# A macaron block in bf16: weight sums before and after a tile's use, and the second output projection by feature halves

## What was changed

The sums of a weight tile are split. `sum_raw` makes blocks 2 and 3 from raw blocks, for tile m + 1 right after tile m has been used (and tile 0's after its first token half), so ahead of the tile's own use; `sum_used` makes block 6 and changes blocks 4 and 5 in place after it. The tile is saved in two transfers, blocks 0 to 3 after `sum_raw` and blocks 4 to 6 after `sum_used`, with a semaphore for each; SyncE issues the second part of tile m, then the first of tile m + 1. In the second output projection the order of groups changes from (chunk, half) to (half, chunk); `Wo` is laid out on the host so that a pair holds four feature rows of one half, so the first two pairs end after 8 groups, and their space is refilled then. VectorE's adds follow the new order.

```diff
@@ -151,11 +151,17 @@
 
+def wo_order(u):
+
+    if u:
+        return [(c, n) for n in range(2) for c in range(NC)]
+    return [(c, n) for c in range(NC) for n in range(2)]
+
+
 def wo_groups(s, u):
-    for c in range(NC):
-        for n in range(2):
-            yield ("wo", s, u, c, n)
-        if u == 0:
+    for c, n in wo_order(u):
+        yield ("wo", s, u, c, n)
+        if u == 0 and n:
             for cy in to_tokens(c):
...
@@ -242,7 +248,8 @@
                 for i in range(4):
-                    yield ("wo", s, u, i), ("wo", s, u, 0, 0), ("wo", s, u, NC - 1, 1)
+                    half = i // 2 if u else 0
+                    yield ("wo", s, u, i), ("wo", s, u, 0, half), ("wo", s, u, NC - 1, half if u else 1)
 
...
@@ -696,12 +708,22 @@
             kind, i = home(p)
-            if kind == "t":
-                sp.wait_ge(w_summed, p - NM + 1)
-                sp.dma_start(out=w_bf[kind][i], in_=blocks(p)).then_inc(w_saved[spot(p)], 16)
-            else:
-                sp.wait_ge(w_cast[spot(p)], cast_count(p))
-                sp.dma_start(out=w_bf[kind][i], in_=pair(p)).then_inc(w_saved[spot(p)], 16)
+            sp.wait_ge(w_cast[spot(p)], cast_count(p))
+            sp.dma_start(out=w_bf[kind][i], in_=pair(p)).then_inc(w_saved[spot(p)], 16)
+
+        def save_tile(f, hs, m, half):
+            p = ITEM_NO[("t", f, hs, m)]
+            a, b = ((0, 2 * D), (2 * D, 7 * 512))[half]
+            sp.wait_ge(w_summed[half], p - NM + 1)
+            sp.dma_start(out=w_bf["t"][home(p)[1]][:, a:b], in_=blocks(p)[:, a:b]).then_inc(w_saved[spot(p)], 16)
+
+        def save_tiles(f, hs, m):
+
+            if m == 0:
+                save_tile(f, hs, 0, 0)
+            save_tile(f, hs, m, 1)
+            if m + 1 < NM:
+                save_tile(f, hs, m + 1, 0)
 
...
@@ -711,13 +733,13 @@
                 for m in range(NM):
-                    save("t", 0, 1, m)
+                    save_tiles(0, 1, m)
                     if m in (4, 5, 7, 9):
                         put(1, (4, 5, 7, 9).index(m))
                     if m in (4, 6, 8, 10):
                         fetch(1, m // 2 - 2)
                 for m in range(NM):
-                    save("t", 1, 0, m)
+                    save_tiles(1, 0, m)
                     if m in (8, 10):
...
@@ -1022,21 +1044,22 @@
             p0 = ITEM_NO[("wo", s, u, 0)]
-            for p in range(p0, p0 + 4):
-                have(p)
-            for c in range(NC):
-                if c % 4 == 0:
+            for c, n in wo_order(u):
+                if c == 0:
+                    have(p0 + 2 * n)
+                    have(p0 + 2 * n + 1)
+                if c % 4 == 0 and (u == 0 or n == 0):
                     t.wait_ge(y2_set, y2_no(s, u, c // 4, KC - 1))
-                for n in range(2):
-                    group = ("wo", s, u, c, n)
-                    out = bank(*group)
-                    bank_free(GROUP_NO[group])
-                    for k in range(KC):
-                        mm = t.matmul(out, Y[u][:, T * k + 128 * c:T * k + 128 * (c + 1)],
-                                      wtile(p0 + k // 2, k % 2)[:, 512 * n:512 * (n + 1)],
-                                      start=(k == 0), stop=(k == KC - 1))
-                    mm.then_inc(psum_full, 1)
-                if u == 0:
+                group = ("wo", s, u, c, n)
+                out = bank(*group)
+                bank_free(GROUP_NO[group])
+                for k in range(KC):
+                    w = pair(p0 + 2 * n + k // 4)
+                    mm = t.matmul(out, Y[u][:, T * k + 128 * c:T * k + 128 * (c + 1)],
+                                  w[:, 512 * (k % 4):512 * (k % 4 + 1)],
+                                  start=(k == 0), stop=(k == KC - 1))
+                mm.then_inc(psum_full, 1)
+                if u == 0 and n:
                     for cy in to_tokens(c):
...
@@ -1242,6 +1265,9 @@
             refill("wo", s, u, 0)
+            if u:
+                a.wait_ge(psum_full, full("wo", s, u, 0, 1))
+                refill("wo", s, u, 2)
             if u == 0:
...
@@ -1385,15 +1411,21 @@
 
-        def sum_weights(p):
-
+        def sum_raw(f, hs, m):
+
+            p = ITEM_NO[("t", f, hs, m)]
             v.wait_ge(w_cast[spot(p)], cast_count(p))
             v.tensor_tensor(block(p, 2), block(p, 0), block(p, 1), ALU.add)
-            v.tensor_tensor(block(p, 3), block(p, 4), block(p, 1), ALU.add)
+            v.tensor_tensor(block(p, 3), block(p, 4), block(p, 1), ALU.add).then_inc(w_summed[0], 1)
+
+        def sum_used(f, hs, m):
+
+            p = ITEM_NO[("t", f, hs, m)]
             step(v.tensor_tensor(block(p, 6), block(p, 0), block(p, 5), ALU.add))
+            v.wait_ge(w_summed[0], p - NM + 1)
+            v.tensor_tensor(block(p, 4), block(p, 4), block(p, 0), ALU.subtract)
             after_step()
-            v.tensor_tensor(block(p, 4), block(p, 4), block(p, 0), ALU.subtract)
-            v.tensor_tensor(block(p, 5), block(p, 5), block(p, 1), ALU.subtract).then_inc(w_summed, 1)
+            v.tensor_tensor(block(p, 5), block(p, 5), block(p, 1), ALU.subtract).then_inc(w_summed[1], 1)
 
...
@@ -1508,11 +1540,15 @@
                 if g == 0:
+                    if m == 0 and (f, hs) != (0, 0):
+                        sum_raw(f, hs, 0)
                     continue
                 if (f, hs) == (1, 0) and m == NM - 1:
                     sum_h(f, hs, m // 2)
                 if (f, hs) != (0, 0):
-                    sum_weights(ITEM_NO[("t", f, hs, m)])
+                    sum_used(f, hs, m)
+                    if m + 1 < NM:
+                        sum_raw(f, hs, m + 1)
                 if (f, hs) == (1, 0) and m % 2 and m < NM - 1:
...
@@ -1742,11 +1778,10 @@
 
-        def wo_adds(s, u, c):
-            for n in range(2):
-                xc = X[u][:, D * c + 512 * n:D * c + 512 * (n + 1)]
-                v.wait_ge(psum_full, full("wo", s, u, c, n))
-                v.tensor_tensor(xc, xc, bank("wo", s, u, c, n), ALU.add).then_inc(wo_add, 1)
+        def wo_sum(s, u, c, n):
+            xc = X[u][:, D * c + 512 * n:D * c + 512 * (n + 1)]
+            v.wait_ge(psum_full, full("wo", s, u, c, n))
+            v.tensor_tensor(xc, xc, bank("wo", s, u, c, n), ALU.add).then_inc(wo_add, 1)
 
...
@@ -1771,15 +1807,15 @@
             gate_y(s, 1, 1)
-            for c in range(NC):
-                wo_adds(s, 1, c)
-                if c < 3:
-                    norm_step(6 * s + 4, 0, 3 + c)
-                if c == 3:
+            for i, (c, n) in enumerate(wo_order(1)):
+                wo_sum(s, 1, c, n)
+                if i in (1, 3, 5):
+                    norm_step(6 * s + 4, 0, 3 + i // 2)
+                if i == 7:
                     v.wait_ge(y_out, att_no(s, 1, KC - 1, 1))
-                    for i in range(5):
-                        sum_x(4 * s + 2, 6 * s + 4, 0, i)
-            v.wait_ge(wo_add, att_no(s, 1, NC - 1, 1))
+                    for q in range(5):
+                        sum_x(4 * s + 2, 6 * s + 4, 0, q)
+            v.wait_ge(wo_add, wo_no(s, 1, NC - 1, 1))
 
...
@@ -1818,14 +1854,14 @@
     wg = _tiles(np.asarray(L0_attn_Wg, np.float32))
-    wo = np.asarray(L0_attn_Wo, np.float32).T.reshape(4, 2, 128, D)
+    wo = np.asarray(L0_attn_Wo, np.float32).T.reshape(2, 4, 128, 2, 512)
     wd = np.asarray(L0_ffn_w_down, np.int32).T.reshape(2, NM // 2, 2, 128, 2, 512).transpose(0, 3, 2, 4, 1, 5)
     shared = dict(
         wgu=np.ascontiguousarray(np.concatenate(
             [gate[:, :, :512], up[:, :, 512:], up[:, :, :512], gate[:, :, 512:]], axis=2)),
         wvq=np.ascontiguousarray(np.stack([wv, wq], axis=2).reshape(8, 128, 2 * D)),
         wgt=np.ascontiguousarray(wg.reshape(4, 2, 128, D).transpose(0, 2, 1, 3).reshape(4, 128, 2 * D)),
-        wo=np.ascontiguousarray(wo.transpose(0, 2, 1, 3).reshape(4, 128, 2 * D)),
+        wo=np.ascontiguousarray(wo.transpose(3, 0, 2, 1, 4).reshape(4, 128, 2 * D)),
         wdown=np.ascontiguousarray(np.stack([wd[:, :, 0, 0], wd[:, :, 1, 1], wd[:, :, 1, 0], wd[:, :, 0, 1]],
...
```

More of the change, by code:

```diff
@@ L300, in saved_count @@
 def saved_count(p):
-    return 16 * sum(1 for q in CASTS if is_saved(q) and spot(q) == spot(p) and q <= p)
+    return 16 * sum(2 if ITEMS[q][0] == "t" else 1
+                    for q in CASTS if is_saved(q) and spot(q) == spot(p) and q <= p)
 LOAD_COUNT = {}
@@ L371, in att_no, with wo_no @@
     return ((s * 2 + u) * 8 + i) * 2 + j + 1
+def wo_no(s, u, c, n):
+    return (s * 2 + u) * 16 + wo_order(u).index((c, n)) + 1
 def pair_no(l, p):
@@ L509, in build_program @@
     xc_set = sem("xc_set")
-    w_summed = sem("w_summed")
+    w_summed = [sem(f"w_summed{i}") for i in range(2)]
     ffn_add = sem("ffn_add")
@@ L789, in bank_free @@
             else:
-                t.wait_ge(wo_add, att_no(a, b, i, j))
+                t.wait_ge(wo_add, wo_no(a, b, i, j))
         def have(p):
@@ L1544, in seed_free @@
                 assert kind == "wo"
```

(9 more changed lines are left out.)

## What the kernel has to compute

```python
def _L0_attn_ref(x, Wq, Wv, Wo, Wg, beta, ln_gamma, ln_beta):
    q = (x @ Wq.T).reshape(B, S, NHEAD, HEAD_DIM)
    v = (x @ Wv.T).reshape(B, S, NHEAD, HEAD_DIM)
    lam = jax.nn.sigmoid(beta).reshape(1, 1, NHEAD, 1)
    state = _ema_scan(lam, v)            # state[t] = lam * state[t-1] + v[t]
    y = (q * state).reshape(B, S, D_MODEL)
    mu = jnp.mean(y, axis=-1, keepdims=True)
    var = jnp.mean(jnp.square(y - mu), axis=-1, keepdims=True)
    y = (y - mu) * jax.lax.rsqrt(var + LN_EPS) * ln_gamma + ln_beta
    y = y * jax.nn.silu(x @ Wg.T)
    return y @ Wo.T

def _L0_ffn_ref(x, w_gate, w_up, w_down):
    wg, wu, wd = (w.astype(x.dtype) / 127.0 for w in (w_gate, w_up, w_down))   # int32 weights
    h = jax.nn.silu(jnp.einsum('bsd,hd->bsh', x, wg)) * jnp.einsum('bsd,hd->bsh', x, wu)
    return jnp.einsum('bsh,dh->bsd', h, wd)

# x (32, 2048, 1024) float32; weights 1024x1024 float32; FFN hidden 3072
x = x + 0.5 * _L0_ffn_ref(_layernorm(x), w_gate, w_up, w_down)
x = x + _L0_attn_ref(_layernorm(x), Wq, Wv, Wo, Wg, beta, ln_gamma, ln_beta)
x = x + 0.5 * _L0_ffn_ref(_layernorm(x), w_gate, w_up, w_down)
```

## The kernel as it stood

| | value |
|---|---|
| median of 3 runs | 4588.86 us (4582.28 to 4589.71) |
| profiled execution, its own time / span | 4583.31 / 4581.8 us |
| spans of the 8 cores | 4561.2 to 4581.8 us |
| TensorE (PE) busy | 4505.3 us (98%) |
| VectorE (DVE) / ScalarE (ACT) busy | 3225.5 (70%) / 1242.7 us (27%) |
| PE waits for cast weights (L852 <- RNG<-wgu), all | 25.3 us in 6 waits, longest 12.6 |
| the same from 160 to 400 us | 20.9 us in 4 waits |
| PE waits for loaded weights (L882 <- RNG<-wgu_b) | 9.5 us in 5 waits, longest 3.0 |
| of these at the start of FFN 2 in sequences 2, 3, 4 | 1.8, 2.1, 3.0 us |
| mean busy share of the DMA engines, 160:200, 200:225, 225:254, 296:330, 330:345 us | 0.59, 0.96, 0.93, 0.70, 1.08 |
| granted PE clock in the same stretches | 1.00, 1.00, 0.88, 1.00, 0.66 |

### One profiled run, no edit

The page is one execution under the profiler, slowest core; times in us unless marked ns, Lnnn a source line. Parts: engine busy times, 40 slices in busy tenths (PEclk is TensorE's granted clock), DMA queues, the critical chain, the costliest instruction groups (busy, mean ns, idle before and its releaser), DMA issues.

```text
span 4581.8 us, 70692 instructions; the slowest of 8 cores (4561.2 to 4581.8 us)
## 1 busy us (share of the span) xinstructions
PE 4505.3 (98%) x21528; PEld 2054.9 (45%) x21528; DVE 3225.5 (70%) x5581; ACT 1242.7 (27%) x2103; POOL 87.8 (2%) x138
## 2 busy tenths in 40 slices
PE   7989999999999999999999999999999999999999
PEld 3434444444444444444444444544444444444444
DVE  3556657777778775677877876677777777677765
ACT  2001133222222213322222221432222222232222
POOL 1000000000000000000000000000000000000000
PEclk9999999999999999999999999999999999999999
DMA  9667563566765541457575543255656554424654
GB/s 136 136 172 198 136 191 98 181 214 192 214 196 170 188 136 63 167 176 219 192 215 190 175 163 102 76 195 182 200 182 200 182 177 148 116 92 166 195 170 151
DMA packets 259628, 761.72 MB, mean 166 GB/s; under 512 B 21440, under 2 KB 115648, under 8 KB 259264
## 3 DMA queue, kind: packets, MB, share of 16 engines
q10 hardware_dynamic: 95472, 537.70, 34.4%
q1 hardware_dynamic: 132464, 132.46, 10.0%
q0 software_dynamic: 31328, 87.04, 9.8%
HBM read 687.39 MB, written 123.21 MB: 177 GB/s over the span
## 4 chain that ended last, share of the span: by engine, by line
PE 94%; DMA 4%; issue 1%; DVE 1%; SPq 0%; ACT 0%; ACTq 0%; POOL 0%; DVEq 0%; POOLq 0%
PE BANK L882 45%; PE BANK L929 23%; PE BANK L839 13%; PE BANK L1035 5%; PE BANK L852 4%; PE BANK L891 3%; DMA RNG<-wgu 1%; DMA RNG<-wgu_b 1%; DMA xb<-XSM 1%; PE BANK L830 1%; PE BANK L817 1%; DMA wgu_b<-RNG 0%; DMA X<-x 0%; SPq L677 0%; DVE BN L1285 0%
## 5 line engine op out<-in xcount | busy, mean ns | idle before, releaser
L882 PE MATMUL BANK<-XN,RNG 128*128 128x512 bf16 x5568 | 1321.7, 379 | 11.2 <-DMA RNG<-wgu_b 9.5
L882 PE MATMUL BANK<-R,RNG 128*128 128x512 bf16 x4176 | 1019.7, 379 | 2.7 <-ACT R L1126 0.4
L882 PEld LDWEIGHTS BANK<-XN,RNG 128*128 128x128 bf16 x5568 | 542.4, 98 | 677.1 <-issue 29.1
L839 PE MATMUL BANK<-XN,RNG 128*128 128x512 bf16 x3072 | 675.8, 380 | 2.1 <-ACT R L1231 2.1
L929 PE MATMUL BANK<-WD,H 128*128 128x512 bf16 x2784 | 635.6, 379 | 0.6 <-DVE H L1496 0.2
L882 PEld LDWEIGHTS BANK<-R,RNG 128*128 128x128 bf16 x4176 | 404.7, 98 | 508.8 <-issue 30.2
L929 PE MATMUL BANK<-WD,R 128*128 128x512 bf16 x2088 | 484.3, 379 | 2.0 <-DVE BANK L1597 1.1
L839 PEld LDWEIGHTS BANK<-XN,RNG 128*128 128x128 bf16 x3072 | 298.3, 98 | 350.9 <-issue 4.6
L1126 ACT ACTIVATE R<-BANK 128x512 f32<-128x512 f32 x348 | 207.7, 597 | 845.2 <-PE BANK L882 844.9
L929 PEld LDWEIGHTS BANK<-WD,H 128*128 128x128 bf16 x2784 | 270.0, 98 | 333.1 <-issue 13.9
L1552 DVE TENSOR_TENSOR BANK<-BANK,R 128x512 f32<-128x512 f32 x348 | 242.1, 696 | 178.1 <-PE BANK L882 170.9
(11 more groups left out here) (98 smaller groups left out, 3204.8 us busy)
## 6 DMA issues: line engine op xcount, KB each, us to landing
RNG<-wgu_b ACTq DMA_DIRECT2D x348, 896.0 KB, 6.0
WD<-wd_b ACTq DMA_DIRECT2D x196, 768.0 KB, 7.8
xb<-XSM SPq DMA_DIRECT2D x76, 512.0 KB, 3.7
XSM<-xb SPq DMA_DIRECT2D x304, 128.0 KB, 5.5
o<-X POOLq DMA_DIRECT2D x30, 1024.0 KB, 7.1
RNG<-wvq_b ACTq DMA_DIRECT2D x56, 512.0 KB, 3.5
wgu_b<-RNG SPq DMA_DIRECT2D x24, 896.0 KB, 8.9
RNG<-wgu POOLq DMA_DIRECT2D x36, 512.0 KB, 12.1
```

Source lines behind the costliest of these rows:

```text
L839: mm = t.matmul(out, w[:, 128 * k:128 * (k + 1)], XN[u][:, T * k + 512 * g:T * k + 512 * (g + 1)], start=(k == 0), stop=(k == KC - 1))
L882: mm = t.matmul(out, w[:, 128 * k:128 * (k + 1)], x, start=(k == 0 and j in FIRST), stop=(k == 3), skip_group_check=(j not in FIRST))
```

## Measured

New time over old: 0.995, so faster.

The kernel became faster: the ratio of the new time to the old is 0.995, with a 95% interval of 0.9934 to 0.9966, which on 4588.86 us is 23 us less (16 to 30). Executions in which one die ran at a lower clock are left out on both sides; the others took 4562.34, 4563.72 and 4565.61 us after the change, against 4582.28 to 4591.07 in four before. The slowest core's span in the profile fell from 4581.8 to 4562.2 us, 19.6 us.

The account below looks back on a forecast made before the run. TensorE, busy 98% of the span, was taken to set the pace, so only its stalls and slow running after them could be won: 12 + 8 = 20 us off 4588.9, predicted 4569 us, range 4557 to 4582.

Parts of the forecast that it names:

- the first term: Last tiles of FFN 0's second half and FFN 1's first: shorter ring stalls and less slow clock, gain 12 us.
- the second: Start of FFN 2: earlier weight load removes 8.9 us of waits, less 1 us for the order; counted as 8.
- The start of FFN 2: Each sequence's wait for late-issued weights: one load goes out some 13 us earlier, so all 8.9 us should vanish.
- The price of the halves: Second output projection: token chunk 4 wanted after 4 groups instead of 8, gating just in time; 1 us taken off.
- The weights' ring: Last tiles of FFN 0's second half and FFN 1's first: stalls of 20.9 us fall to some 11.
- The slow clock: Cold TensorE after the ring stalls costs some 6 us more; the change gives back 2 to 3.
- The other side: VectorE waits for casts, gating slips 2 to 3 us per sequence, weights gain nothing: 4600 us; slower given 0.04.

Follow-up runs that it names:

- the weights part alone: The changed kernel with the second output projection put back as before, split sums and two-part saves kept; ratio 0.996 (0.9926 to 0.9994).
- the late load: The whole change, but ring space of the first two output-weight pairs refilled only at the projection's end; 4578.18 us in one execution.

## Afterwards

### Why the prediction was right in its sum, and where a term was mis-sized

**The time.** The forecast was 4569 us, 20 us less, within 4557 to 4582; measured was a ratio of 0.995, 23 us less (16 to 30). The main cause is that TensorE, busy 98% of the span, stands idle less in two places, and each is faster by itself: with only the split sums and saves the ratio is 0.996 (0.9926 to 0.9994), with only the second output projection by feature halves 0.9961 (0.9936 to 0.9986). The mean core's span, median over all executions, falls by 11.2 us with the first alone, 12.0 us with the second alone, and 21.4 us with both (4575.7 to 4554.3).

Both mechanisms came as forecast. That the sum came so near is in part luck: on the slowest core of the profiles the first term was 12 us and measured 8.5, the second was 8 us and measured 10.6, and the two errors cancel.

**The start of FFN 2.** I expected the waits of 1.95, 1.8, 2.1 and 3.0 us to vanish, since the load of a weight tile goes out half a projection earlier: right, and shown. With the same order by halves but the load left at the projection's end, all four waits came back (first product stages of FFN 2 304.1 us in sum, against 300.7 before the change and 292.8 with it; 73.10 us each when nothing waits). I set this term at 8 us: 8.9 us of waits, less 1 us for the order's price. On the mean core it was 7.9 us. On the slowest core it was 10.6 us: its four stages lost 2.11, 1.96, 2.24 and 4.99 us above 73.10 before, and 0, 0, 0.71 and 0 after. The waits were priced as bare idle time, but the longest is followed by a slow clock, which was left out of this term. TensorE's timeline before, slowest core, start of FFN 2 in the fourth sequence:

```profile
4133.16 1.03 PE L882 MATMUL BANK<-XN,RNG 128*128 128x512 bf16 x4
4137.20 1.76 PE L882 MATMUL BANK<-XN,RNG 128*128 128x512 bf16 x4 [3.01 <-DMA RNG<-wgu_b]
```

And the windows before and behind that wait's end (the third number from the right is the granted clock):

```profile
4132.00:4137.00 5.00, 2.19 (x11) 0.71 (x8) 0.84 (x2) 1.19 (x2) 0.00 (x0) 1.00 0.94 284
4137.00:4142.00 5.00, 4.80 (x15) 1.93 (x16) 0.70 (x1) 0.81 (x2) 0.00 (x0) 0.66 0.70 261
```

A share of 0.66 means that part of these 5 us ran at the lower of the two levels, 1.2 instead of 2.4 GHz, after 3.01 us of idleness; that stage lost 4.99 us for waits of 3.01 and 0.36. The Trainium skill, "Advanced Engine Details and Errata", section "Clock Domains", says that the array's clock is gated to 1.2 GHz when idle. The trace agrees, with the granted clock of 0.66 behind this wait.

**The price of the halves.** Chunk 4 is wanted after four groups instead of eight, and I took off 1 us in case VectorE's gating came late. It came 0.6 us early in the first sequence, and the projection takes 27.5 us in every sequence on every core, before and after: the price was nothing.

**The weights' ring.** I counted on half of the 20.9 us of stalls, 10 us, plus 2 to 3 us of slow clock behind them, 12 in all. The mechanism was right (a shorter stretch of sums and saving behind a tile's last use lets the next cast start sooner), the size was not: the two tile stages together fell by 8.5 us on the slowest core (94.88 to 91.55 and 98.53 to 93.41), and by only 3.7 us on the mean core. The mis-sized term is the waits, which fell by 6.1 us, to 14.8, and not by 10. The slow clock gave back what I counted: beyond their waits and 82.9 us of products each, the two stages took 6.8 us before and 4.4 after.

Where the waits fell short: the long one became 4.4 us shorter, 8.2 instead of 12.6. Ahead of it 3/7 of the bytes took 6.58 us to save instead of 10.03, and the cast behind took 18.95 instead of 19.77 us, with the DMA engines 1.05 busy both times. The waits in FFN 0's second half became only 1.6 us shorter, 6.7 instead of 8.3. I had named the reason and not priced it: the save there is issued behind the activation exchange, 63.3 us into the stage before and after, so that moving sums ahead wins nothing, and the smaller save takes 10.57 instead of 12.63 us. The Trainium skill, "DMA: Bandwidth & Descriptors", section "Issuing engines are not separate DMA queues", says that transfers interleave on the same 16 DMA engines whichever engine issued them. The casts, issued by GpSimd, agree with that: one of 512 KB took 19.77 us beside saves issued by SyncE and ScalarE, and one of the same size 5.22 us (issued at 267.60 us) with the DMA engines 0.57 busy.

**What the prediction did not see.** The down projection of FFN 1 behind these tiles became shorter too, from 40.2 to 37.4 us on the mean core, though not on the slowest one (37.6 and 37.7). The activation exchange is issued just behind the last tile's save; with 384 KB instead of 896 KB ahead of it, TensorE's wait there on one core fell from 4.29 to 1.00 us. When each tile was saved in one transfer again, with the sums left split, this stage went back to 40.75 us. Another wait of 1.1 us in it, for VectorE behind its last sums, fell to 0.3 us wherever two sums had been moved ahead.

**The other side.** The feared case, normalisation held up on VectorE by waits for casts and gating late at every projection, 4600 us, did not come: the second output projection was not held up in any sequence on any core.

**Sums and transfers.** Both halves of the weights' part count. Added to the projection by halves, the two sums moved ahead take the mean core's median from 4563.8 to 4558.4 us, and the split transfer takes it on to 4554.3. How the tile stages alone divide between them isn't settled: with one save per tile they took 183.0 us together, without either 185.8 and 185.3, with both 180.2 to 182.1.

### What to carry to other kernels

Where ring space goes round through use, sums, a save and a new load, move in front of the last use what doesn't need it, and split the save there; but size the gain by the chain ahead of the longest wait: here the DMA engines were full while the new load ran (1.05 busy before and after), and it took 18.95 us still. Order a product so that a part of its operands is finished early, if the next stage waits for their space: one early load removed a wait in each of four sequences at no cost. Read the gain from all cores by stage and over several executions, and count in what a slow clock can cost behind a wait: here 1.4 to 3.1 us behind 16 of the 21 waits of 2.2 to 3.8 us.

### What the runs showed of the hardware that was not expected

A short wait can cost TensorE more than itself. On the slowest core before the change, waits of 1.95, 1.8 and 2.1 us at the start of FFN 2 cost 2.11, 1.96 and 2.24 us a stage; one of 3.01 us (with 0.36 before it) cost 4.99 us. With the order by halves but the load left late, one of 3.78 us (with 0.36) cost 6.84 us, with four matmuls in 1.86 instead of 1.03 us and a granted clock of 0.56.

The three kernels that load late (the one before, the weights part alone, the late load) have 96 such stages. The longest wait in each decides only in part. All 11 stages with one of 2.63 us or more lost 4.5 to 6.8 us. Of the 10 with one of 2.19 to 2.61 us, five lost 4.0 to 5.0 us and five 2.5 to 2.8. With 2.08 us or less, none lost over 2.5 us. So a stage whose wait was 2.19 us lost 4.18 (granted clock 0.66 in the 5 us behind it), and one whose wait was 2.61 us lost 2.76 (1.00). With the load left late, 11 of 32 stages took over 77 us, where before the change 2 of 32 did: their waits were a little longer (2.08 us against 1.73 on average), and more of them ended in the slow clock.
